# Graph layer with a segment maximum: lookups in halves with double-buffered one-hots, gathers by indices from whole tables

**Trace summary.** How to read it: one execution, slowest core, us unless ns; L and a number is a source line. 1 busy time by engine, 2 the same in 40 slices (tenths; PEclk the granted TensorE clock), 3 DMA queues, 4 the chain that set the end, 5 groups by cost and what they waited for, 6 DMA issues and landing times. The chain is left out here.

```text
span 1545.9 us, 22364 instructions
## 1 busy us (share of the span) xinstructions
PE 1141.0 (74%) x6090; PEld 745.0 (48%) x6090; DVE 1244.6 (81%) x3559; ACT 579.0 (37%) x1375; POOL 955.1 (62%) x996
## 2 busy tenths in 40 slices
PE   3777777757666662777777776777739888888996
PEld 2444444435454442545555554555326655555564
DVE  4799989895666663688888888888709999999999
ACT  2222222221212210222222222222228777777885
POOL 6777777774555543677777776777445555455540
PEclk9899999987888885899999999999859999999998
DMA  8565655644555543677787776777637666667662
GB/s 161 154 168 152 169 152 154 164 137 123 140 143 139 139 124 93 173 234 221 225 232 215 230 236 190 225 230 215 192 108 213 198 203 199 201 202 209 201 199 76
DMA packets 256133, 275.80 MB, mean 178 GB/s; under 512 B 123588, under 2 KB 196556, under 8 KB 256009
## 3 DMA queue, kind: packets, MB, share of 16 engines
q1 hardware_dynamic: 174638, 113.75, 25.9%
q0 software_dynamic: 38176, 77.02, 22.5%
q10 hardware_dynamic: 43194, 83.59, 14.5%
HBM read 171.29 MB, written 102.82 MB: 177 GB/s over the span
## 5 line engine op out<-in xcount | busy, mean ns | idle before, releaser
L365 POOL DMA_INDIRECT item<-in_x,index x392 | 382.3, 975 | 186.7 <-issue 112.2
L706 POOL DMA_INDIRECT item_b<-near,index_b x392 | 372.8, 951 | 163.2 <-issue 110.2
L949 POOL DMA_INDIRECT item_n<-both,node_index x196 | 193.3, 986 | 185.2 <-DMA node_index<-pair_first 120.1
L191 PE MATMUL picked<-high,src_hot 128*128 128x196 bf16 x784 | 192.4, 297 | 136.0 <-DVE src_hot L180 136.0
L210 DVE TENSOR_TENSOR_SCAN messages<-bars,messages 96x512 f32<-96x512 bf16 x98 | 125.9, 1285 | 139.0 <-issue 118.3
L191 PE MATMUL picked<-low,src_hot 128*128 128x196 bf16 x784 | 191.3, 295 | 0.0
L210 DVE TENSOR_TENSOR_SCAN messages_b<-bars,messages_b 96x512 f32<-96x512 bf16 x98 | 125.6, 1281 | 63.0 <-PE messages_b L743 63.0
L191 PEld LDWEIGHTS picked<-high,src_hot 128*128 128x128 bf16 x784 | 98.1, 125 | 157.0 <-DVE src_hot L180 152.3
L588 ACT ACTIVATE rows<-rows_t 128x384 f32<-128x384 f32 x98 | 48.1, 491 | 333.8 <-PE rows_t L405 333.8
L867 ACT ACTIVATE rows_b<-rows_tb 128x384 f32<-128x384 f32 x98 | 48.1, 490 | 280.6 <-PE rows_tb L751 277.3
L413 PE MATMUL hist<-cols_hot,rows_hot 125*128 125x392 bf16 x400 | 107.2, 397 | 56.0 <-DVE cols_hot L489 56.0
(11 more groups left out here) (124 smaller groups left out, 2171.8 us busy)
## 6 DMA issues: line engine op xcount, KB each, us to landing
both<-rows_b ACTq DMA_DIRECT2D x97, 384.0 KB, 3.7
src_side<-feat ACTq DMA_DIRECT2D x97, 256.0 KB, 2.2
feat_b<-src_side SPq DMA_DIRECT2D x97, 256.0 KB, 4.1
near<-rows ACTq DMA_DIRECT2D x97, 192.0 KB
rows_b<-near SPq DMA_DIRECT2D x97, 192.0 KB
xs<-in_x SPq DMA_DIRECT2D x97, 192.0 KB, 3.3
out<-result SPq DMA_DIRECT2D x97, 192.0 KB
src_row<-src_rows SPq DMA_DIRECT2D x98, 128.0 KB, 3.6
```

The costliest lines, as they stand in the source:

```text
L191: last = nc.tensor.matmul(picked[:, u, 0:COLS2], src_hot[:, k, u:GROUP:U], part[:, k:GROUPS:ROWS2, :], start=(k == 0 and part is high), st ...
L365: p.indirect_dma_start(item[g.slot][0:g.parts, u, 0:D], None, x[:, :], bass.IndirectOffsetOnAxis(ap=index[g.slot][0:g.parts, u:u + 1], axi ...
L706: nc.gpsimd.indirect_dma_start(item[g.slot][0:g.parts, u, :], None, near[:, :], bass.IndirectOffsetOnAxis(ap=index[g.slot][0:g.parts, u:u ...
L949: nc.gpsimd.indirect_dma_start(item[g.slot][0:g.parts, 2 * h:2 * h + 2, :].rearrange("p u d -> p (u d)"), None, both[:, :], bass.IndirectO ...
```

**Old kernel.**

| what | value |
|---|---|
| time, median of 3 runs | 1542.07 us (1539.49 to 1544.16) |
| time of the profiled execution | 1547.65 us |
| its span | 1545.9 us |
| TensorE matmuls busy | 1141.0 us (74%) |
| VectorE busy | 1244.6 us (81%) |
| ScalarE busy | 579.0 us (37%) |
| GpSimd busy | 955.1 us (62%) |
| mean granted clock of TensorE | 0.91 |
| lookup matmuls, 1568 | 192.4 + 191.3 us |
| gathers of A, B, C | 382.3, 372.8, 193.3 us |
| DMA traffic | 275.80 MB, mean 178 GB/s |

**Task.**

```python
def _egnn_conv(x, src, dst, edge_attr, W_msg, W_edge, W_root, b):
    msg = x[src] @ W_msg + edge_attr @ W_edge
    agg = jax.ops.segment_max(msg, dst, num_segments=x.shape[0])
    agg = jnp.where(jnp.isneginf(agg), 0.0, agg)
    return agg + x @ W_root + b
c1 = leaky_relu(_egnn_conv(X, src, dst, edge_attr, W1_msg, W1_edge, W1_root, b1))
c2 = leaky_relu(_egnn_conv(c1, src, dst, edge_attr, W2_msg, W2_edge, W2_root, b2))
x = _layernorm(x + c2)          # x: (50000, 96), edge_attr: (50000, 32), float32
```

**Change tried.** Each lookup is split into two halves (columns u = 0, 1 and u = 2, 3): TensorE and VectorE do the first half at one place of a group and the second at another. `src_hot` has two buffers, and VectorE writes the one-hots of lookup m + 2 at the end of the group of lookup m. In stage B the forward scan goes ahead of the sum that makes `feat`, and TensorE's products ahead of the lookup. The gathers of A take their indices straight from `src_all`, which is loaded in 7 chunks of 14 groups, the first of them at the start, and those of C straight from `pair_first`; the small index tiles and their 98 loads each are gone. SyncE loads a lookup row four lookups ahead but six groups later in its program, and the bars of a group two groups later in its program.

```diff
-            src_hot = sb("src_hot", [P, ROWS2, GROUP], bf16)
+            src_hot = [sb(f"src_hot{n}", [P, ROWS2, GROUP], bf16) for n in range(2)]
...
             def hot_rows(dve, m):
                 dve.wait_ge(src_row_loaded[m.quad], (m.quad_round + 1) * 16)
-                if m.index >= 1:
-                    dve.wait_ge(picked_ready, m.index)
+                if m.back(2):
+                    dve.wait_ge(picked_ready, 2 * (m.index - 1))
...
-            def pick_rows(pe, m):
-                pe.wait_ge(src_hot_ready, 4 + m.index + 1)
-                if m.index >= 1:
-                    pe.wait_ge(looked_up, m.index)
-                for u in range(U):
+            def pick_rows(pe, m, half):
+                if half == 0:
+                    pe.wait_ge(src_hot_ready, 4 + m.index + 1)
+                if m.back(1):
+                    pe.wait_ge(looked_up, 2 * (m.index - 1) + half + 1)
+                for u in range(2 * half, 2 * half + 2):
...
-            def pick_columns(dve, m):
-                dve.wait_ge(picked_ready, m.index + 1)
-                for u in range(U):
+            def pick_columns(dve, m, half):
+                dve.wait_ge(picked_ready, 2 * m.index + half + 1)
+                for u in range(2 * half, 2 * half + 2):
...
# stage A, SyncE
-                        sp.dma_start(index[g.slot][0:g.parts, :],
-                                     src[bass.ds(g.start, g.width)].rearrange("(p u) -> p u", u=U))\
-                            .then_inc(index_loaded[g.slot], 16)
                         if g.index == 0:
+                            load_chunk(0)
...
-                            load_bars(g)
+                            if g.index >= SLOTS + 2:
+                                load_bars(g.back(2))
...
+                            for c in range(1, CHUNKS):
+                                load_chunk(c)
...
-                        if g.index in LOOKUP_A:
-                            load_src_row(sp, Group(LOOKUP_A[g.index] + 1))
+                        if g.index - ROWS_AFTER in LOOKUP_A:
+                            load_src_row(sp, Group(LOOKUP_A[g.index - ROWS_AFTER] + 4))
...
# stage A, GpSimd
-                        pool.wait_ge(index_loaded[g.slot], (g.round + 1) * 16)
+                        if g.index % CHUNK == 0:
+                            wait_for_chunk(pool, g.index // CHUNK)
...
-                                bass.IndirectOffsetOnAxis(ap=index[g.slot][0:g.parts, u:u + 1], axis=0),
+                                bass.IndirectOffsetOnAxis(ap=src_all[0:g.parts, g.index * U + u:g.index * U + u + 1],
+                                                          axis=0),
...
# stage A, TensorE
                         if g.index in LOOKUP_A:
-                            pick_rows(pe, Group(LOOKUP_A[g.index]))
+                            pick_rows(pe, Group(LOOKUP_A[g.index]), 0)
                         products(g)
                         if g.back(1):
                             go_back(g.back(1))
+                        if g.index in LOOKUP_A:
+                            pick_rows(pe, Group(LOOKUP_A[g.index]), 1)
...
# stage A, VectorE
                         if g.index in LOOKUP_A:
-                            pick_columns(dve, Group(LOOKUP_A[g.index]))
-                            hot_rows(dve, Group(LOOKUP_A[g.index] + 1))
+                            pick_columns(dve, Group(LOOKUP_A[g.index]), 0)
...
                         running_maximum_back(g, back, messages).then_inc(scanned_back, 1)
+                        if g.index in LOOKUP_A:
+                            pick_columns(dve, Group(LOOKUP_A[g.index]), 1)
+                            hot_rows(dve, Group(LOOKUP_A[g.index] + 2))
...
# stage B, SyncE
-                    for j in range(SLOTS):
-                        load_node_index(sp, Group(j))
...
# stage B, TensorE
                         arrive(g)
-                        if g.index in LOOKUP_B:
-                            pick_rows(pe, Group(LOOKUP_B[g.index]))
                         if g.back(1):
                             products(g.back(1))
+                        if g.index in LOOKUP_B:
+                            pick_rows(pe, Group(LOOKUP_B[g.index]), 0)
                         if g.back(2):
                             go_back(g.back(2))
+                        if g.index in LOOKUP_B:
+                            pick_rows(pe, Group(LOOKUP_B[g.index]), 1)
...
# stage B, VectorE
+                        if g.back(1):
+                            scan_forward(g.back(1))
                         dve.wait_ge(lower_ready, g.index + 1)
                         v.scalar_tensor_tensor(out=feat[g.slot][0:D, 0:g.width], in0=pre[g.pair][:, 0:g.width],
...
-                        if g.back(1):
-                            scan_forward(g.back(1))
                         if g.index in LOOKUP_B:
-                            pick_columns(dve, Group(LOOKUP_B[g.index]))
-                            if LOOKUP_B[g.index] + 1 < GROUPS:
-                                hot_rows(dve, Group(LOOKUP_B[g.index] + 1))
+                            pick_columns(dve, Group(LOOKUP_B[g.index]), 0)
                         if g.back(1):
                             scan_backward(g.back(1))
+                        if g.index in LOOKUP_B:
+                            pick_columns(dve, Group(LOOKUP_B[g.index]), 1)
+                            if LOOKUP_B[g.index] + 2 < GROUPS:
+                                hot_rows(dve, Group(LOOKUP_B[g.index] + 2))
...
# stage C, GpSimd
-                    pool.wait_ge(node_index_loaded[g.slot], (g.round + 1) * 16)
...
-                            bass.IndirectOffsetOnAxis(ap=node_index[g.slot][0:g.parts, h:h + 1], axis=0),
+                            bass.IndirectOffsetOnAxis(ap=pair_first[0:g.parts, g.index * PAIRS + h:g.index * PAIRS + h + 1],
+                                                      axis=0),
```

More of the change, by code:

```diff
@@ L49 @@
 NEAR_AFTER = 4
+CHUNK = 14
+CHUNKS = GROUPS // CHUNK
+ROWS_AFTER = 6
 SLOPE = 0.01
@@ L133, in build_gnn @@
         filled = sb("filled", [P, GROUPS, U])
-        node_index = [sb(f"node_index{n}", [P, PAIRS], i32) for n in range(SLOTS)]
-        node_index_loaded = [sem(f"node_index_loaded{n}") for n in range(SLOTS)]
         engine_step = sem("engine_step")
-        def load_node_index(sp, g):
-            sp.dma_start(node_index[g.slot][0:g.parts, :], pair_first[0:g.parts, bass.ds(g.index * PAIRS, PAIRS)])\
-                .then_inc(node_index_loaded[g.slot], 16)
         with ExitStack() as edges:
@@ L176, in hot_rows @@
                 dve.wait_ge(src_row_loaded[m.quad], (m.quad_round + 1) * 16)
-                if m.index >= 1:
-                    dve.wait_ge(picked_ready, m.index)
+                if m.back(2):
+                    dve.wait_ge(picked_ready, 2 * (m.index - 1))
                 for k in range(ROWS2):
-                    last = nc.vector.tensor_scalar(src_hot[:, k, :], src_row[m.quad][:, :], row_of[:, k:k + 1],
+                    last = nc.vector.tensor_scalar(src_hot[m.pair][:, k, :], src_row[m.quad][:, :], row_of[:, k:k + 1],
                                                    None, ALU.is_equal)
                 last.then_inc(src_hot_ready, 1)
-            def pick_rows(pe, m):
-                pe.wait_ge(src_hot_ready, 4 + m.index + 1)
-                if m.index >= 1:
-                    pe.wait_ge(looked_up, m.index)
-                for u in range(U):
+            def pick_rows(pe, m, half):
[4 more added lines that the diff above has]
+                for u in range(2 * half, 2 * half + 2):
                     for k in range(ROWS2):
                         for part in (high, low):
-                            last = nc.tensor.matmul(picked[:, u, 0:COLS2], src_hot[:, k, u:GROUP:U],
+                            last = nc.tensor.matmul(picked[:, u, 0:COLS2], src_hot[m.pair][:, k, u:GROUP:U],
                                                     part[:, k:GROUPS:ROWS2, :], start=(k == 0 and part is high),
@@ L222, in build_gnn @@
                 WIDE = D + DE
-                index = [sb(f"index{n}", [P, U], i32) for n in range(SLOTS)]
                 item = [sb(f"item{n}", [P, U, WIDE]) for n in range(SLOTS)]
@@ L231, in build_gnn @@
                 rows_t = ps("rows_t", [P, U, D])
-                index_loaded = [sem(f"index_loaded{n}") for n in range(SLOTS)]
+                src_landed = [sem(f"src_landed{n}") for n in range(CHUNKS)]
                 attr_loaded = [sem(f"attr_loaded{n}") for n in range(SLOTS)]
@@ L271, in build_gnn @@
                 hist = ps("hist", [P, COLS])
-                dst_loaded, src_loaded, src_all_loaded = sem("dst_loaded"), sem("src_loaded"), sem("src_all_loaded")
+                dst_loaded, src_loaded = sem("dst_loaded"), sem("src_loaded")
                 weights_loaded = sem("weights_loaded")
@@ L280, in build_gnn, with wait_for_chunk, load_chunk @@
                 block = phase.enter_context(nc.Block())
```

(44 more changed lines are left out.)

**Forecast.** It took the closed VectorE-TensorE lookup circle to bound A, and gathers to be close to the bound in B. The sum was 1542 - 58 (A) - 12 (B) + 1 = 1473; it predicted 1472 us, range 1446 to 1508.

**Effect.** Faster: a run takes 5.8% less time than it did.

The kernel after takes 1454.12 us, median of 4 runs (1452.64 to 1455.88), against 1543.12 us for the kernel before in the same comparison: a ratio of 0.9421, 95% interval 0.939 to 0.9452. It is 89 us faster. The prediction was 1472 us, range 1446 to 1508.

A forecast was written before the change was run, and what follows sets the result against it.

The forecast's parts named there:

- The circle and its opening: Stage A lookups: VectorE and TensorE wait on each other in turn; two one-hot buffers and halves let them overlap.
- GpSimd ... isn't the bound, since it is eight groups ahead: Stage A lookups: GpSimd, 107.14 us busy, loses its 36.6 us of index waits and does not set the pace.
- the 5.3 that was put down for VectorE and TensorE: Stage A lookup groups: estimated 5.3 us a group after the change instead of 6.9, with 4.4 us of work on either engine.
- The size of A's gain: Stage A's 36 lookup groups: 1.6 us less for each, 58 us less in all.
- The way to the other side that I named: TensorE, fed smaller pieces, stays at or below clock 0.81; 7 us a group, B loses slack: 1550 us; slower 0.04.
- Stage B: 12 us predicted: All of stage B: about 12 us less, from shorter VectorE waits for messages.
- That the gathers are the bound in B: Stage B: gathers close to the bound already, 336.0 us busy and 99.8 us of fixed spacing in 450 us.
- VectorE's wait for messages: Stage B stretch: waits of 59.7 us shrink only until GpSimd issues without a gap, about 14 us less.
- GpSimd's 36.6 us of waits for indices: Stage A lookups: these waits disappear, but GpSimd was not the bound.
- The first chunk: Start of the kernel: loading indices for 14 groups instead of one costs 2 us.
- Stage C: unchanged: Stage C: VectorE is busy 373.95 of 400 us and did not wait for node indices; 1 us gain at most.

**Why the prediction was right in its direction and range, and which step of it failed.**

The kernel went from 1543.12 to 1454.12 us, ratio 0.9421 (0.939 to 0.9452). The main cause is that the circle of a lookup in stage A opened (one-hots, matmuls, products, forward scan, read, one-hots again), and that with it TensorE's clock rose. A's 36 lookup groups fell from 249.3 to 173.6 us, which is 75.7 of the 91.8 us between the two traces. It takes both parts of the change. With the halves but one buffer of one-hots the kernel took 1528.68 us and these groups 244.2 us; with two buffers but whole lookups 1524.71 us and 242.1 us. Beside the rest of the change, one part is worth 5 to 7 us there, both together 76. An estimate parts the clock from the circle: a round of the kernel before whose lookup matmuls all ran at full clock took 5.8 us, and 36 of those would be 209 us. So some 40 of the 75.7 us are what the low clock had cost, and some 35 the shorter path.

**The circle and its opening.** The prediction read from the waits for one-hots (83.1 us) and ahead of the forward scan (79.3 us) that neither engine was full and that a closed chain set the pace. That was right: after the change the first wait is a single one of 5.2 us.

**The step that failed: "GpSimd ... isn't the bound, since it is eight groups ahead".** It is the bound. At the first lookup matmul it had issued 262 of A's 392 gathers, which is 65 groups, so it was less than four groups ahead, and the other 130 took it until 511 us with nothing but the fixed 0.3 us between two. 130 gathers at 1.28 us are 166 us of the 173.6. While the lead lasted, VectorE set the pace (51.1 of the first 54.2 us busy, 4.2 us a round); after that TensorE's loader waited for gathered rows again and again. In all it waited 28.0 us for them there; no such wait stands among those of the kernel before. With every fourth gather left out these groups took 153.1 us. The wrong step did the forecast no harm, by luck: the gathers' pace, 4.8 us a group, happened to lie below the 5.3 that was put down for VectorE and TensorE. Eight slots say how far an engine may be ahead, not how far it is; the count of its instructions up to that time says that, and the prediction had no such row.

**The size of A's gain: 58 us predicted, 75.7 measured.** The pace of 5.3 us a group was an estimate with a slack of 0.9 us on the 4.4 us of VectorE's work; measured are 4.8 us, and 4.3 with fewer gathers. The slack was put too high, and TensorE's work was read at a clock of 0.81, with no term for its rise. It rose from 0.80 to 0.93 of 2.4 GHz, and TensorE's busy time for the same 932 instructions fell from 161.33 to 133.18 us. The way to the other side that I named, TensorE at a low clock because it is fed in small pieces, did not come about; it did where the lookups stayed whole: there TensorE idled 1.98 us in each round, the mean clock was 0.76, and from the fourth round on the lookup matmuls started 0.16 us apart instead of 0.09. A round took 6.8 us instead of the 5.3 at full clock, which ate the gain of the second buffer. The Trainium skill, "TensorE: Matmul & The Clock Gate", section "What's actually happening", says that the throttled state is the default and that activity releases it. The traces agree at the upper end: the clock was 0.93, 0.92 and 0.98 where TensorE's matmuls were idle for least, 40, 36 and 31 us of the stretch (in the kernel after, with the small index tiles put back, and with fewer gathers). Among the other three the idle time alone does not order it: 0.76 (whole lookups), 0.80 (before) and 0.86 (one buffer) stand beside 72, 88 and 98 us. Why whole lookups settled in rounds at the low clock, where the kernel before came back to full clock in 8 of 35, stays open.

**Stage B: 12 us predicted; 6.5 us in its groups and 6.9 us ahead of them, 13.4 in all.** That the sum is near is in part luck. That the gathers are the bound in B was right: with every fourth gather left out B took 414.5 us between its first and its last forward scan instead of 478.1. VectorE's wait for messages, which was to shrink a little, did not (63.0 us before, 65.7 after). Half of B's gain lies at the change of stage, which the prediction did not name: SyncE issued eight loads of node indices first, 5.04 us, and B's first `feat_b` load went out 8.8 us after SyncE's first issue of the stage; in the kernel after it is 3.5 us. The kernel before:

```profile
601.11 5.04 SPq L142 DMA_DIRECT2D node_index<-pair_first  x8
...
609.89 0.35 SPq L665 DMA_DIRECT2D feat_b<-src_side  x1
```

Counted from the end of A's last backward scan that load went out at 12.7 and 8.7 us, so 4.0 of the 6.9 us lie there. This last was read from the traces and not tried alone. Between the starts of its first and last forward scan B took 484.8 us before, 478.1 after, 477.7 with one buffer and 476.5 with whole lookups, so undoing either of the two alone lost B nothing. A kernel without both was not run. What is left, the forward scan and the products put ahead and the later loads, was not parted either, so the cause of B's 6.5 us stays open.

**The index tables in A: no bound removed.** GpSimd's 36.6 us of waits for indices were called no bound, and no run speaks against it: with the small index tiles put back in A the kernel took 1458.96 us, ratio 0.9442 (0.9422 to 0.9463), and GpSimd waited for them 0.3 us in the lookup groups. The first chunk cost 1.5 us where 2 were foreseen: the first gather went out at 5.1 us instead of 3.6.

**Stage C: unchanged**, 428.4 and 427.8 us, as predicted. GpSimd's waits for node indices there (110.8 us) were beside VectorE's path.

**What to carry to other kernels.**

When two engines hand work to each other in a circle, add up the circle before and after each part of a change: here a second buffer and a split were worth 5 to 7 us apiece and 76 us together, since each alone left a closed circle that took nearly the old time. Then ask for the engine behind the ones you free, by counting what it has already issued at that time: how far it may run ahead is no measure of how far it does. And where TensorE is one of the two, read its granted clock beside the sum, and in the very microseconds in which it works, as it can take back what a shorter circle gave.

**What the runs showed of the hardware.**

A gather of 128 rows took GpSimd 0.95 us as a rule and 0.30 us to the next, so 1.25 us at best; four of them are 5.0 us a group, above VectorE's 4.3. A's lookup groups took 4.8 and not 5.0 us because 14 of their 144 gathers had been issued before. The Trainium skill, "DMA: Bandwidth & Descriptors", section "SWDGE vs HWDGE vs iDMA", says that for a DMA issued from GpSimd one of its cores computes the descriptors in software. The trace agrees in so far as GpSimd's gathers follow each other at that spacing when nothing holds them up.

What a busy figure of TensorE is worth: with the same 932 TensorE instructions in the stretch, its busy time was 170.52 us at a mean granted clock of 0.76, 161.33 at 0.80, 146.53 at 0.86, 133.18 at 0.93 and 121.75 at 0.98. The longer busy times are the same work at a lower clock. The mean over a stretch does not say when the clock was low: in a round with whole lookups it was 0.50 in the 2.6 us of the 16 lookup matmuls and 0.98 in the last 2.3 us, in which TensorE was busy for 0.36.
